# Attention with residual LayerNorm on eight cores: row buffers, last O banks and the order of the last program

### What is the reference?

```python
x, adj = (128, 128, 512) float32, (128, 128, 128) int32   # 16 heads of 32
q, k, v = heads(x @ Wq + bq), heads(x @ Wk + bk), heads(x @ Wv + bv)
scores = einsum('bhqd,bhkd->bhqk', q, k) / sqrt(32)
scores = where(adj[:, None] == 0, -inf, scores)
out = einsum('bhqk,bhkd->bhqd', softmax(scores), v)
y = x + out.transpose(0, 2, 1, 3).reshape(b, s, 512) @ Wo + bo
result = (y - mean(y)) / sqrt(var(y) + 1e-5)               # over the last axis
```

### What does the change do?

`rows` has eight slots instead of six. Rows 12 to 15 are loaded together at the end of SyncE's iteration 11. GpSimd adds bo to batches 9 to 15 in its iteration 12; with no wait in between that is right behind the addition for batch 8. ScalarE and VectorE split rows 12 to 15 in iteration 13 instead of in the last one. O of batch 11 goes to `kq_bank` (before: `pT_bank[0]`), O of batch 12 to `oy_bank` (before: `kq_bank`), and the attention outputs of the last two iterations to `kq_bank`. VectorE's residual of batch 11 moves behind two mask additions and one maxima of iteration 15. The final scales are computed for two batches per instruction.

```diff
-    ROW_SLOTS = 6
+    ROW_SLOTS = 8
...
         def o_bank(b, slot=None):
-            if b < FINAL:
+            if b < FINAL - 1:
                 return pT_bank[slot][:]
-            return kq_bank[:] if b == FINAL else scores[:, b - FINAL - 1, :]
+            return (kq_bank[:], oy_bank[:])[b - FINAL + 1] if b <= FINAL else scores[:, b - FINAL - 1, :]
...
-        def ot_bank(half):
-            return scores[:, HC - 1, :] if half == 1 else oy_bank[:]
+        def ot_bank(u, half=None):
+            if half == 1:
+                return scores[:, HC - 1, :]
+            return oy_bank[:] if u < LAST - 1 else kq_bank[:]
...
# SyncE
-                if u + 1 < NB:
+                if u + 1 < FINAL:
                     load_rows(u + 1)
+                elif u + 1 == FINAL:
+                    for b in range(FINAL, NB):
+                        load_rows(b)
...
# GpSimd
-            def minus_mean_scaled(b):
-                cell = slice(b % GB, b % GB + 1)
-                pool.wait_ge(rstd_ready, b + 1)
-                nc.gpsimd.tensor_scalar(shift[:, cell], mean_var[:, b % GB, 0:1], rstd[:, cell], -1.0,
-                                        ALU.mult, ALU.mult).then_inc(shift_ready, 1)
+            def final_scales(b):
+                two = slice(b % GB, b % GB + 2)
+                pool.wait_ge(mean_ready, b + 2)
+                nc.gpsimd.tensor_tensor(var_eps[:, two], mean_var[:, two, 1], eps[:],
+                                        ALU.add).then_inc(var_ready, 2)
+                nc.gpsimd.tensor_scalar(minus_mean[:, two], mean_var[:, two, 0], -1.0, None,
+                                        ALU.mult).then_inc(minus_ready, 1)
+                pool.wait_ge(var_ready, b + 2)
+                nc.gpsimd.tensor_tensor(rstd[:, two], var_eps[:, two], minus_half[:],
+                                        ALU.pow).then_inc(rstd_ready, 2)
+                pool.wait_ge(minus_ready, (b - FINAL) // 2 + 1)
+                pool.wait_ge(rstd_ready, b + 2)
+                nc.gpsimd.tensor_tensor(shift[:, two], minus_mean[:, two], rstd[:, two],
+                                        ALU.mult).then_inc(shift_ready, 2)
...
-                for b in o_batches(u + 1) if u < LAST else ():
+                for b in o_batches(u + 1) if u < FINAL else ():
                     add_bo(b)
-                if u == LAST - 1:
-                    add_bo(FINAL)
-                    add_bo(FINAL + 1)
-            add_bo(FINAL + 2)
-            add_bo(FINAL + 3)
-            for b in range(FINAL, NB):
-                inverse_deviation(b)
-                if b < NB - 1:
-                    minus_mean_scaled(b)
+                if u == FINAL:
+                    for b in range(FINAL - 3, NB):
+                        add_bo(b)
+            final_scales(FINAL)
+            final_scales(FINAL + 2)
...
# ScalarE, for u in range(2, LAST)
+                if u == FINAL + 1:
+                    for b in range(FINAL, NB):
+                        rows_high(b)
                 if u > 2:
                     k_out(u + 1)
...
             exps(LAST, 3)
-            for b in range(FINAL, NB):
-                rows_high(b)
...
# VectorE, for u in range(2, LAST)
                 for b in o_batches(u - 1):
                     result(b)
+                if u == FINAL + 1:
+                    for b in range(FINAL, NB):
+                        rows_low(b)
                 masked_maxima(u, 0)
                 masked_maxima(u, 2)
                 q_out(u + 1)
                 oT_low(u - 1)
                 normalise(u, 0)
                 normalise(u, 1)
-                evict(u, A)
                 if u < LAST - 1:
+                    evict(u, A)
                     normalise(u, 2)
                     normalise(u, 3)
-            masked_maxima(LAST, 0)
+            masked_scores(LAST, 0)
+            masked_scores(LAST, 1)
+            maxima(LAST, 0)
+            residual(FINAL - 1)
+            maxima(LAST, 1)
             normalise(LAST - 1, 2)
             normalise(LAST - 1, 3)
             masked_maxima(LAST, 2)
-            oT_low(LAST - 1)
             moments_of(FINAL - 1)
             mean_and_variance(FINAL - 1)
+            oT_low(LAST - 1)
             normalise(LAST, 0)
+            result(FINAL - 1)
             normalise(LAST, 1)
-            result(FINAL - 1)
             normalise(LAST, 2)
             normalise(LAST, 3)
-            for b in range(FINAL, NB):
-                rows_low(b)
...
# TensorE
-                elif o_batch(u, i) is not None:
+                elif u < LAST - 1 and o_batch(u, i) is not None:
                     pe.wait_ge(y_added, o_batch(u, i) + 1)
...
# attention_out
+                if u == LAST - 1:
+                    pe.wait_ge(y_added, FINAL)
...
-            pe.wait_ge(q_ready, NU)
+            pe.wait_ge(o_lo_ready, LAST - 1)
             output_projection(FINAL, None, (0, 1))
```

More of the change, by code:

```diff
@@ L97, in gnn_attention @@
         shift = sb("shift", [P, GB])
-        minus_half = sb("minus_half", [P, 1])
-        eps = sb("eps", [P, 1])
+        minus_mean = sb("minus_mean", [P, GB])
+        minus_half = sb("minus_half", [P, 2])
+        eps = sb("eps", [P, 2])
         scores = bank("scores", [P, HC, GB * S])
@@ L133, in gnn_attention @@
         rows_hi_ready, rows_lo_ready = sem("rows_hi_ready"), sem("rows_lo_ready")
-        shift_ready, final_normed = sem("shift_ready"), sem("final_normed")
+        minus_ready, shift_ready, final_normed = sem("minus_ready"), sem("shift_ready"), sem("final_normed")
         def w_staged(w, i):
@@ L246, in load_rows @@
                     sp.wait_ge(xT_lo_first, KC + b + 1)
-                elif b < ROW_SLOTS:
+                elif b < GB + 2:
                     sp.wait_ge(*((w_lo_ready[Q], KC) if b == GB else (w_lo_ready[O], 1)))
@@ L332, in inverse_deviation @@
                 pool.wait_ge(mean_ready, b + 1)
-                nc.gpsimd.tensor_tensor(var_eps[:, cell], mean_var[:, b % GB, 1:2], eps[:],
+                nc.gpsimd.tensor_tensor(var_eps[:, cell], mean_var[:, b % GB, 1:2], eps[:, :1],
                                         ALU.add).then_inc(var_ready, 1)
                 pool.wait_ge(var_ready, b + 1)
-                nc.gpsimd.tensor_tensor(rstd[:, cell], var_eps[:, cell], minus_half[:],
+                nc.gpsimd.tensor_tensor(rstd[:, cell], var_eps[:, cell], minus_half[:, :1],
                                         ALU.pow).then_inc(rstd_ready, 1)
-            def minus_mean_scaled(b):
-                cell = slice(b % GB, b % GB + 1)
-                pool.wait_ge(rstd_ready, b + 1)
-                nc.gpsimd.tensor_scalar(shift[:, cell], mean_var[:, b % GB, 0:1], rstd[:, cell], -1.0,
-                                        ALU.mult, ALU.mult).then_inc(shift_ready, 1)
+            def final_scales(b):
[12 more added lines that the diff above has]
+                                        ALU.mult).then_inc(shift_ready, 2)
             nc.gpsimd.memset(ident[:], 0.0).then_inc(cleared, 1)
@@ L421, in oT_high @@
                 upto(act, y_done, GB * ((u - OT_SLOTS) // KC + 1))
-                nc.scalar.activation(oT_cells(u)[0][:, cols], ot_bank(half)[:, cols], ACT.Identity,
+                nc.scalar.activation(oT_cells(u)[0][:, cols], ot_bank(u, half)[:, cols], ACT.Identity,
                                      bias=bias(V, u % KC)).then_inc(o_hi_ready, 1)
@@ L558, in oT_low @@
                 hi, lo = oT_cells(u)
-                nc.vector.scalar_tensor_tensor(lo[:, cols], ot_bank(half)[:, cols], bias(V, u % KC),
+                nc.vector.scalar_tensor_tensor(lo[:, cols], ot_bank(u, half)[:, cols], bias(V, u % KC),
                                                hi[:, cols].bitcast(F32), ALU.add,
@@ L782, in attention_out @@
                         h = HC * c + j
-                        last = nc.tensor.matmul(ot_bank(half)[DH * j:DH * (j + 1), i * S:(i + 1) * S],
+                        last = nc.tensor.matmul(ot_bank(u, half)[DH * j:DH * (j + 1), i * S:(i + 1) * S],
                                                 v[:, (GB * g + i) % V_SLOTS, DH * h:DH * (h + 1)],
```

### Where does the old version spend its time?

How to read it: one execution, slowest core, us unless ns; L and a number is a source line. 1 busy time by engine, 2 the same in 40 slices (tenths; PEclk the granted TensorE clock), 3 DMA queues, 4 the chain that set the end, 5 groups by cost and what they waited for, 6 DMA issues and landing times.

```text
span 266.6 us, 5773 instructions; the slowest of 8 cores (265.1 to 266.6 us)
## 1 busy us (share of the span) xinstructions
PE 252.6 (95%) x2084; PEld 206.2 (77%) x2084; DVE 208.6 (78%) x386; ACT 177.7 (67%) x649; POOL 62.3 (23%) x88
## 2 busy tenths in 40 slices
PE   7699999999999999999999999999999999888890
PEld 7588887888888878788887878788887878676770
DVE  1649899878859697987949598987939798978972
ACT  3558787898678492938769393837659293868833
POOL 1020000039630703022340613016000302300614
PEclk9799999999999999999999999999999999999998
DMA  6999000505030241303040110303000010300104
GB/s 130 294 312 305 26 4 30 129 0 130 24 108 0 74 95 45 88 0 91 0 130 0 43 50 25 106 0 120 0 4 0 32 50 2 119 0 4 39 2 157
DMA packets 11837, 18.48 MB, mean 69 GB/s; under 512 B 1440, under 2 KB 3488, under 8 KB 11808
## 3 DMA queue, kind: packets, MB, share of 16 engines
q1 hardware_dynamic: 11808, 18.10, 23.0%
HBM read 13.90 MB, written 4.19 MB: 68 GB/s over the span
## 4 chain that ended last, share of the span: by engine, by line
PE 87%; DVE 3%; POOL 3%; DMA 2%; issue 1%; ACT 1%; SPq 0%; POOLq 0%; ACTq 0%; DVEq 0%
PE kq_bank L692 32%; PE pT_bank L692 30%; PE pT_bank L768 11%; PE scores L753 7%; PE oy_bank L783 6%; DMA probsT<-xT 2%; POOL rows L327 1%; PE oy_bank L692 1%; POOL rstd L336 1%; ACT probs L405 1%; DVE probs L551 1%; PE scores L820 1%; DVE probs L529 0%; DVE neg_max L537 0%; POOL var_eps L333 0%
## 5 line engine op out<-in xcount | busy, mean ns | idle before, releaser
L405 ACT ACTIVATE probs<-probs,neg_max 128x128 f32<-128x128 f32 x256 | 99.0, 389 | 5.1 <-DVE neg_max L537 5.1
L529 DVE TENSOR_TENSOR probs<-scores,mask_add 128x512 f32<-128x512 f32 x64 | 41.1, 683 | 23.1 <-PE scores L753 16.3
L551 DVE TENSOR_TENSOR probs<-probs,inv_sum 128x512 f32<-128x512 f32 x64 | 47.0, 734 | 2.2
L405 ACT ACTIVATION_READ_ACCUMULATOR probs<-probs,neg_max 128x1 f32 x256 | 48.2, 188 | 0.0
L415 ACT ACTIVATE probsT<-pT_bank 128x512 f32<-128x512 f32 x64 | 34.7, 594 | 16.0 <-PE pT_bank L768 16.0
L398 ACT ACTIVATE k_all<-kq_bank,bias_cols 128x512 f32<-128x512 f32 x16 | 11.0, 686 | 49.7 <-PE kq_bank L692 49.7
L537 DVE TENSOR_REDUCE neg_max<-probs 128x4 f32<-128x512 f32 x64 | 40.6, 676 | 0.0
L768 PE MATMUL pT_bank<-ident,probs 128*128 128x128 f32 x256 | 34.4, 276 | 2.5 <-DVE rows L575 0.9
L768 PEld LDWEIGHTS pT_bank<-ident,probs 128*128 128x128 f32 x256 | 28.4, 140 | 7.6 <-DVE probs L551 2.5
L333 POOL TENSOR_TENSOR var_eps<-mean_var,eps 128x1 f32<-128x1 f32 x16 | 3.0, 190 | 133.3 <-DVE mean_var L594 133.3
L692 PE MATMUL kq_bank<-xT_hi,wk_hi 128*128 128x512 f32 x64 | 25.8, 404 | 2.2 <-DVE xT_lo L507 2.1
(11 more groups left out here) (103 smaller groups left out, 439.1 us busy)
## 6 DMA issues: line engine op xcount, KB each, us to landing
rows<-x SPq DMA_DIRECT2D x16, 256.0 KB, 3.7
result<-rows SPq DMA_DIRECT2D x16, 256.0 KB, 2.0
x_raw<-xT SPq DMA_DIRECT2D x8, 256.0 KB, 3.0
probsT<-xT SPq DMA_DIRECT2D x4, 256.0 KB, 6.6
adj_in<-adj SPq DMA_DIRECT2D x16, 64.0 KB, 6.2
probs<-Wv SPq DMA_DIRECT2D x4, 256.0 KB, 8.1
rows<-xT SPq DMA_DIRECT2D x4, 256.0 KB, 9.1
probs<-Wk SPq DMA_DIRECT2D x2, 256.0 KB, 5.5
```

What stands on the lines that cost most here:

```text
L405: last = nc.scalar.activation(probs[two][:, h, :], probs[two][:, h, :], ACT.Exp, bias=neg_max[:, two, h:h + 1], accum_out=exp_sum[:, two, ...
L529: nc.vector.tensor_tensor(probs[u % 2][:, heads(i), :], scores[:, :, i * S:(i + 1) * S], mask_add[:, g % 2, i, :].unsqueeze(1).broadcast_t ...
L551: nc.vector.tensor_tensor(probs[two][:, heads(i), :], probs[two][:, heads(i), :], inv_sum[:, two, heads(i)].unsqueeze(2).broadcast_to([P, ...
```

### What were the times without the change?

| what | before |
|---|---|
| time, median of three (lowest, highest) | 267.61 us (267.47, 267.67) |
| profiled execution: time | 268.38 us |
| its span on the slowest core (core 2) | 266.6 us |
| spans of all eight cores | 265.1 to 266.6 us |
| PE busy | 252.6 us (95%) |
| DVE busy | 208.6 us (78%) |
| ACT busy | 177.7 us (67%) |
| POOL busy | 62.3 us (23%) |
| granted TensorE clock, mean of core 2 | 0.991 |

### What happened to the run time?

Run time went down by 0.77%.

The changed kernel takes 265.33 us (265.09 to 266.15, four runs) against 267.64 us (267.47 to 267.71); the ratio is 0.9923, 95% interval 0.9900 to 0.9946. The profiled execution took 265.35 us, with a span of 263.5 us on its slowest core (core 4) and 262.3 to 263.5 us over all cores.

The account below looks back on a forecast made before the run. TensorE, 95% busy, was taken to set the pace, so its late waits and the tail count. 1.6 + 0.6 + 0.2 - 0.1 = 2.3 us takes 267.6 to 265.3 us, between 264.4 and 266.3.

Parts of the forecast that it names:

- The step on the bo additions: Last batches' bo additions on GpSimd delay ScalarE's splits and evictions; TensorE waits 0.85 us; splits in iteration 13 return 0.6 us.
- the first step: Iteration 14: two mask additions and a maxima fill VectorE's 1.69 us idle time; transposes start about 1.6 us sooner.
- The step on the tail: Behind the last matmul: pairs shorten the last rstd by some 0.6 us; with waiting and crowded stores, 0.2 us gained.
- The price in iterations 11 and 13: Four row subtractions delay iteration 13's masks by about 1.2 us, perhaps 0.1 us lost; eight bo additions enter iteration 11.
- the feared way to slower: Each of eight additions holds VectorE 0.9 us, 7.2 us against 4.10 us idle: 3.1 us lost, 268.4 us; slower 0.03.

### Why was the prediction right in size, and where it was wrong?

**The main cause is iteration 14, by the mechanism that was forecast.** VectorE was idle for 1.69 us, waiting for the output projection of batch 11, while the scores of iteration 15 were ready; the transposes in turn waited 0.88 us for its residual and 0.65 us for a normalisation. The prediction filled VectorE's idle time with mask additions and a maxima and counted 1.6 us, carried to the last transposes by packed TensorE work. Measured on every core from the start of iteration 14 (the first matmul of its K projection), the last transposes come 1.86 us sooner. 0.10 us of that is there already at the scores of iteration 15, so the step itself is 1.76 us. With VectorE's old order put back and the new bank kept, all 1.76 us were lost: the 0.88 us wait was gone, and the wait for the normalisation grew from 0.65 us to 1.73 us. With the new order kept and the old bank put back, 0.80 us were lost. So the order alone is worth 0.96 us, the bank alone nothing, and the bank on top of the order 0.80 us.

**The step on the bo additions had the chain right and its cause too narrow.** It said that late additions on GpSimd delay ScalarE's splits and evictions, so that TensorE waits 0.85 us, and that moving the splits to iteration 13 returns 0.6 us. The wait fell to 0.34 us, and the two pairs of last transposes, 1.88 us apart before, are 1.37 us apart: 0.5 us. But with additions and splits put back in the last program, and nothing else, they stayed 1.37 us apart. The additions for the last two batches stand behind the scales of batch 11 in GpSimd's program, and those wait for the mean of batch 11. The change also moves the moments, from which that mean comes, ahead of the low part of the attention output, for which VectorE waits (core 0, before, then after):

```profile
244.42 0.75 DVE L559 SCALAR_TENSOR_TENSOR oT_lo<-oy_bank,bias_cols,oT_hi 128x512 fp32r<-128x512 f32 x1 [1.10 <-ACT oT_hi L422]
...
245.80 0.18 DVE L594 BATCH_NORM_AGGREGATE mean_var<-moments 128x2 f32<-128x6 f32 x1
...
246.07 0.19 POOL L333 TENSOR_TENSOR var_eps<-mean_var,eps 128x1 f32<-128x1 f32 x1 [18.36 <-DVE mean_var L594]
...
247.18 3.02 POOL L327 TENSOR_TENSOR rows<-rows,bo_all 128x512 f32<-128x512 f32 x2
```

```profile
241.61 0.18 DVE L607 BATCH_NORM_AGGREGATE mean_var<-moments 128x2 f32<-128x6 f32 x1
242.08 0.75 DVE L572 SCALAR_TENSOR_TENSOR oT_lo<-kq_bank,bias_cols,oT_hi 128x512 fp32r<-128x512 f32 x1 [0.29 <-ACT oT_hi L434]
```

The mean stands 3.82 us ahead of the last transposes before and 5.69 us after. With the moments put back it is 3.82 us again; with VectorE's old order in iteration 14 and the moments left early it stays 5.69 us, so this gain comes from the place of the moments and not from the first step. The wait returned in full (0.85 us, 0.54 us lost at the end) only when additions, splits and moments were all late. With only the moments late nothing was lost. The change repairs this wait twice. The prediction has no term for the moments, and gave the whole gain to the splits.

**The step on the tail had the wrong sign.** It expected 0.2 us from scales in pairs: 0.6 us less until the last rstd, less a crowding of stores. From the fourth and last mean of VectorE to the end took 5.66 us before and takes 6.01 us after, 0.35 us more. VectorE's last result did start 0.72 us closer behind that mean (1.43 us against 2.15 us). But a pair waits for its second mean, so ScalarE's first result starts later, its results follow without gaps, and the four stores reach the DMA queues in one block at up to 410 GB/s. With the scales computed one batch at a time in the changed kernel, the end came 41.40 us after the start of iteration 14, with pairs 41.85 us, although the last result was ready 0.30 us sooner with pairs. The timed medians, 265.51 and 265.33 us, do not separate the two; the traces do, core by core. The crowding was named but sized too small: 0.2 us was left as gain where 0.35 us was lost.

**The price in iterations 11 and 13 was absorbed, and one part turned to a gain.** The prediction feared eight bo additions in a row behind iteration 11, against 4.10 us of idle time, and allowed 0.1 us of loss from four row subtractions (the low parts of rows 12 to 15) in iteration 13. In the changed kernel on core 0 the additions and two of VectorE's multiplies (probabilities by inverse sums) meet:

```profile
178.79 7.53 POOL L333 TENSOR_TENSOR rows<-rows,bo_all 128x512 f32<-128x512 f32 x6
186.63 3.01 POOL L333 TENSOR_TENSOR rows<-rows,bo_all 128x512 f32<-128x512 f32 x2 [0.30 <-DMA rows<-x]
...
186.99 1.48 DVE L564 TENSOR_TENSOR probs<-probs,inv_sum 128x512 f32<-128x512 f32 x1
188.59 1.59 DVE L564 TENSOR_TENSOR probs<-probs,inv_sum 128x512 f32<-128x512 f32 x1
...
190.91 0.69 DVE L564 TENSOR_TENSOR probs<-probs,inv_sum 128x512 f32<-128x512 f32 x1
```

Only two multiplies were held, for 0.8 and 0.9 us, since the masks, maxima and evictions beside the other six additions take their usual time; VectorE's idle time shrank from 4.1 to 2.6 us on that core, and iteration 14 started no later. So the feared way to slower, a hold of 0.9 us for each of eight additions, came to 1.7 us for two of them, inside the idle time. The Trainium skill, "SBUF — State Buffer", section "SBUF: two separate sides", calls the shared port pair of VectorE and GpSimd an exclusive lock held for the whole instruction, which also takes in VectorE operations with two SBUF inputs. The trace agrees: a multiply of two SBUF tensors goes from 0.69 to 1.59 us beside a running addition, while the maxima, with one SBUF input, keep 0.64 us each. In iteration 13 the four row subtractions started VectorE's masks 0.72 us later (5.65 us behind the start of the iteration against 4.93 us, core 0), where 1.2 us was feared, and iteration 14 followed after 15.16 us in both kernels: none of the 0.1 us reached the end. The gain of 0.10 us ahead of the scores of iteration 15 goes with the additions that left iteration 14, since one of them held up a scaling of VectorE (core 0, before, then after):

```profile
225.00 2.71 POOL L327 TENSOR_TENSOR rows<-rows,bo_all 128x512 f32<-128x512 f32 x2
225.06 1.50 DVE L599 TENSOR_SCALAR rows<-rows,mean_var,rstd 128x512 f32<-128x512 f32 x1 [0.44 <-POOL rstd L336]
```

```profile
225.09 0.55 DVE L612 TENSOR_SCALAR rows<-rows,mean_var,rstd 128x512 f32<-128x512 f32 x1 [0.44 <-POOL rstd L342]
```

So an operation that reads a single SBUF tensor can be held as well as one that reads two. With two additions back in iteration 14 it took 1.49 us again, and the gain was gone (10.64 us against 10.65 us before).

**Why 265.3 us was met.** By steps from iteration 14 on, 1.6 + 0.6 + 0.2 - 0.1 = 2.3 us were forecast; 1.86 + 0.51 - 0.35 = 2.02 us are what the traces give (2.03 us by the ends of the spans), 0.10 us of the first term being the gain just named. Too little was counted in iteration 14 and too much in the tail. The timed difference, 2.31 us, has some 0.3 us more. In the profiled executions the rest lies ahead of iteration 14, where the start of a core scatters by over 1 us (221.16 to 222.75 us before, 220.39 to 221.54 us after). The two latest cores before were granted 0.63 and 0.64 of the clock from 8 to 12 us, and no core after was; but single cores of kernels with parts of the change put back were too (0.66 to 0.69), and they began iteration 14 at 222.51 to 222.64 us, so the change does not prevent it. The cause of the 0.3 us stays open, and the exact agreement is luck.

### What carries over to other kernels?

When an engine waits for a result although later work is ready, move that work into the gap, and give the late result its own buffer: here the order was worth 0.96 us, the buffer nothing alone and 0.80 us on top of the order. Before crediting a moved piece of work with a vanished wait, ask what released it, as a change of order upstream may have removed the wait already. At the end of a kernel, count from the first store as well as from the last result: batching small steps shortened the compute and lengthened the whole.

### What did the runs show of the hardware that was not expected?

The same gap on TensorE cost some cores their clock and others not. With VectorE's old order, where TensorE waits 1.73 us for a normalisation, it was busy for 0.27 and 0.28 us of the 2 us from 238 to 240 us on cores 1 and 0; core 1 was granted 0.50 of the clock (1.2 GHz) in 242 to 244 us and core 0 all of it (2.4 GHz). Cores 1, 6 and 7 ended about 1.5 us later behind the start of iteration 14 than the other five (44.95 to 45.19 us against 43.44 to 43.53 us). So a wait of 1.73 us can cost the slowest core almost as much again. Over ten executions of that kernel 26 of 80 cores had a mean granted clock of 0.989 or less, against 13 of 192 over 24 executions of the kernel before, low clocks at start-up counted in both.

In the tail a power on GpSimd over 128x2 takes 0.71 us where one over 128x1 takes 0.55 us: the pair costs less than two single ones, and it was still no gain here, because of what waited for it.
